# Cross-attention with a mixture of experts: the third and fourth gathers of rows and the fourth transpose move forward in their engines' order

## The edit

On GpSimd, in slot 6, the third gather moves from behind the subtraction for q (`low_q`) and the second `low_p` to directly behind the first `low_p`; the fourth gather moves from behind the scatter `add_rows(m, ..., 0)` to ahead of it. On SyncE, in slot 7, the fourth transpose moves from the end of the slot to its beginning, ahead of the load of x, the store of x1 and the copy of the maxima's rows. All instructions stay the same and the waits inside the moved functions too.

```diff
@@ SyncE
                     if soon and k == 6:
                         turn_rows(m1, 2)
+                    if soon and k == 7:
+                        turn_rows(m1, 3)
                     if k == 7 and on(i + 1):
                         load_x(i + 1)
                     if k == 7 and on(i - 2):
...
                     b, p = mtu(i, k - 1)
                     if k % 2 == 1 and on(b):
                         max_rows(b, p)
-                    if soon and k == 7:
-                        turn_rows(m1, 3)
@@ GpSimd
                 for k in range(8):
                     low_p(i, k, 0)
+                    if k == 6 and soon:
+                        gather(m1, par, 2)
                     if k == 0 and before:
                         add_rows(m - 1, par, 3)
...
                     if k == 2 and soon:
                         gather(m1, par, 1)
                     if k == 6 and soon:
-                        gather(m1, par, 2)
+                        gather(m1, par, 3)
                     if k == 6 and now:
                         add_rows(m, 1 - par, 0)
-                    if k == 6 and soon:
-                        gather(m1, par, 3)
                     if k == 7 and now:
                         add_rows(m, 1 - par, 1)
```

## The computation

```python
def reference(x, ctx_512, L0_ffn_router_w, L0_ffn_w1, L0_ffn_w2):   # x (64, 256, 1024), ctx (64, 256, 256)
    # attention: 32 query heads on 8 key/value heads of 32; q = layernorm(x), k = v = ctx
    scores = einsum("bkgsd,bktd->bkgst", qh, kh) / sqrt(32)
    x = x + einsum("bkgst,bktd->bkgsd", softmax(scores), vh)     # heads put back side by side
    # mixture of experts: 8 experts, two for each token
    xf = layernorm(x).reshape(-1, 1024)
    topk_vals, topk_idx = top_k(xf @ router_w.T, 2)
    x_sorted = xf[argsort(topk_idx.reshape(-1)) // 2]
    gate, up = split(ragged_dot(x_sorted, swapaxes(w1, 1, 2), counts), 2)   # w1 (8, 1408, 1024)
    y2 = ragged_dot(silu(gate) * up, swapaxes(w2, 1, 2), counts)            # w2 (8, 1024, 704)
    return x + (y2[inv] * exp_w[:, None]).reshape(T, 2, 1024).sum(axis=1)
```

## Baseline

| what | value |
|---|---|
| median of 3 runs | 9247.35 us (9239.3 to 9258.0) |
| profiled execution, its time | 9241.14 us |
| span of its profile | 9239.4 us |
| mean granted TensorE clock | 0.932 of full speed |
| PE busy (matmul) | 8189.3 us, 89% |
| DVE busy | 5039.0 us, 55% |
| ACT busy | 4569.7 us, 49% |
| POOL busy | 3679.6 us, 40% |
| line 644, transpose `e_xt<-e_xg`, SyncE queue | 220 issues, median 7.2 us to landing |
| line 1143, gather `e_xg<-xn_parts`, GpSimd queue | 220 issues, median 6.2 us to landing |

### Its profile

How to read it: one execution, slowest core, us unless ns; L and a number is a source line. 1 busy time by engine, 2 the same in 40 slices (tenths; PEclk the granted TensorE clock), 3 DMA queues, 4 the chain that set the end, 5 groups by cost and what they waited for, 6 DMA issues and landing times. The chain is left out here.

```text
span 9239.4 us, 205319 instructions
## 1 busy us (share of the span) xinstructions
PE 8189.3 (89%) x69220; PEld 4687.0 (51%) x69220; DVE 5039.0 (55%) x10628; ACT 4569.7 (49%) x7066; POOL 3679.6 (40%) x4975
## 2 busy tenths in 40 slices
PE   4455679999999999999999999999999999899999
PEld 3333345555555545555554555555555555367776
DVE  8768975555665555556555555555555565111111
ACT  3467765555555555555555555555555555111111
POOL 0056654444444444444444444444444444111111
PEclk7666679999999999999999999999999999999999
DMA  9965457776666777666677766667776676588886
GB/s 370 328 219 144 103 135 182 183 179 166 179 179 174 180 177 179 169 174 176 177 183 179 179 169 174 177 173 186 179 179 170 174 180 173 128 291 276 272 269 213
DMA packets 1579570, 1778.36 MB, mean 192 GB/s; under 512 B 1197128, under 2 KB 1217608, under 8 KB 1578576
## 3 DMA queue, kind: packets, MB, share of 16 engines
q1 hardware_dynamic: 1485552, 1479.33, 57.2%
q0 software_dynamic: 93152, 287.65, 12.7%
HBM read 1103.63 MB, written 407.16 MB: 164 GB/s over the span
## 5 line engine op out<-in xcount | busy, mean ns | idle before, releaser
L870 PE MATMUL e_y<-e_xt,e_w 128*128 128x512 f16 x14520 | 3607.5, 387 | 331.8 <-DMA e_xt<-e_xg 313.7
L1356 DVE TENSOR_REDUCE a_nmax<-a_mx 128x2 f32<-128x512 f32 x2048 | 1403.9, 687 | 2159.5 <-PE a_mx L765 2150.1
L1194 POOL TENSOR_TENSOR a_pl<-a_p,a_ph 128x512 f16<-128x512 f32 x1024 | 1235.2, 1207 | 3129.2 <-ACT a_ph L960 3129.0
L959 ACT ACTIVATE a_p<-a_sc,a_escale 128x512 f32<-128x512 f32 x1882 | 1300.8, 691 | 2364.8 <-PE a_sc L748 2256.2
L870 PEld LDWEIGHTS e_y<-e_xt,e_w 128*128 128x128 f16 x14520 | 1395.9, 99 | 1809.9 <-issue 458.8
L896 PE MATMUL e_y<-e_w,e_yt 128*128 128x512 f16 x7480 | 1809.5, 379 | 29.7 <-ACT e_yt L1043 29.3
L960 ACT ACTIVATE a_ph<-a_sc,a_escale 128x512 f16<-128x512 f32 x1882 | 1289.5, 685 | 0.9 <-issue 0.9
L896 PEld LDWEIGHTS e_y<-e_w,e_yt 128*128 128x128 f16 x7480 | 708.2, 97 | 782.1 <-issue 53.4
L765 PE MATMUL a_mx<-a_ks,a_qs 96*128 96x256 f16 x4096 | 853.1, 292 | 114.8 <-DVE a_nmax L1356 101.5
L748 PE MATMUL a_sc<-a_qs,a_ks 128*128 128x512 f16 x1882 | 743.0, 395 | 193.5 <-ACT a_ph L960 105.6
L1864 PE MATMUL h_y<-h_xt,h_w 128*128 128x256 f16 x6600 | 737.4, 274 | 79.5 <-DMA h_xt<-h_xg 41.9
(11 more groups left out here) (205 smaller groups left out, 9548.6 us busy)
## 6 DMA issues: line engine op xcount, KB each, us to landing
e_w<-w_parts SPq DMA_DIRECT2D x935, 512.0 KB, 4.5
h_w<-w_parts SPq DMA_DIRECT2D x425, 512.0 KB, 6.8
w_parts<-w_parts SPq DMA_DIRECT2D x136, 512.0 KB, 4.7
a_x<-in_x SPq DMA_DIRECT2D x64, 1024.0 KB, 6.3
a_xres<-in_x SPq DMA_DIRECT2D x64, 1024.0 KB, 6.1
out<-a_xres SPq DMA_DIRECT2D x64, 1024.0 KB
xn_parts<-a_xhl SPq DMA_DIRECT2D x64, 1024.0 KB
xn_parts<-e_xg SPq DMA_DIRECT2D x56, 1024.0 KB, 13.1
```

The source lines that it names most:

```text
L870: last = pe.matmul(Y[:, bank, :], w1r[:, t % RING, h, pw, :], xT[:, px, h, :], start=r == 0, stop=r == 3 * HT - 1)
L959: act.activation(PF[:, q, :], src, ACT.Exp, scale=escale[:, sp_:sp_ + 1])
L1194: pool.tensor_tensor(PL[:, kv % 2, q // 2, q % 2, :], PF[:, q, :], PH[:, kv % 2, q // 2, q % 2, :], ALU.subtract).then_inc(n["p_low"], 1)
L1356: dve.reduce_max(nmax[:, half, kv * G + 2 * gp:kv * G + 2 * gp + 2], MX[:, q % 2, :, :], AX.X, negate=True).then_inc(n["maxed"], 1)
```

## Timing with the edit

The edit saved 4.8% of the run time.

The kernel takes 8807.22 us (median of 4 runs, 8799.5 to 8816.8) against 9247.67 us before (9239.3 to 9258.0): a ratio of 0.9524, 95% interval 0.9507 to 0.9540, so 440 us less. The profiled execution took 8806.12 us, its span 8804.4 us.

What follows compares the result with a forecast made beforehand. TensorE was taken to set the pace, waiting for the transposed rows `e_xt`. Waits of 304 us plus about 115 us of half-speed clock sum to 419, taking 9247 to about 8828 us, range 8780 to 8910.

Steps and rivals of the forecast that it cites:

- What bounds the stretch: TensorE sets the pace, waiting longest for transposed rows `e_xt` before the first expert product: 303.9 us over 48 of 55 blocks.
- How much earlier the transpose goes: On SyncE, the fourth transpose is issued at about 5019.5 instead of 5032.2 in the step shown, 12.5 us earlier.
- How long the transpose takes: TensorE starts 10.7 us after the fourth transpose's issue; moved, it should be done about 5 us before TensorE asks.
- 304 us of waits: TensorE's waits on `e_xt` at the start of a step: nearly all 304 us should go.
- about 115 of clock: TensorE's half-speed stretch after the wait: half of 5.5 us lost in some 40 to 48 steps, about 115 us.
- The way to the other side: SyncE, held by the fourth gather, sends later transfers late; TensorE waits about 2 us more per step, 9350 us; slower 0.02.

## Looking back

### Why the prediction was right, and the term in it that was mis-sized

**The outcome.** Forecast 8828 us, range 8780 to 8910; measured 8807.22 us, 0.9524 of before. The main cause: the fourth DMA transpose of an expert block's rows, which SyncE issues, no longer queues behind the load of x and what is in flight with it, so it is done before TensorE wants the rows. With that one transpose moved ahead and the gathers left in their old order, the kernel takes 8792.23 us (0.9506 of before, 95% interval 0.9490 to 0.9522); with the gathers moved and the transpose left, 9238.19 us (0.9992, 0.9983 to 1.0002). The gathers' move shows no gain in either case.

**What bounds the stretch: right.** The prediction said that TensorE sets the pace and waits for one thing only, the transposed rows. Its wait on them between 1430 and 7980 us of the span fell from 303.9 to 1.4 us, no wait of its size took its place (the largest new one of the products on a transfer is 6.6 us in all, on expert weights), and with the transpose issued still later (into the next step) the wait rose by 191 us and the time by 199.

**How much earlier the transpose goes: right.** 12.5 us were forecast. TensorE asks for the rows when it has nothing else left ahead of the product that reads them; in the median the transpose is issued 15.82 us before that, where it was 3.12, so 12.7 us earlier. With SyncE's order changed alone it is issued 12.0 us before, and that suffices; the other 3.8 are the gathers' and buy nothing.

**How long the transpose takes: wrong in size.** The prediction took the 10.7 us from its issue to the product as the transpose's own time, and so expected it to be done about 5 us before TensorE asks. It landed 9.6 us before, 6.1 us after its issue (medians of single blocks). Much of the 10.7 was the traffic ahead of it. With the load of x and the store of x1 put behind the transpose, which stays behind the copy of the maxima's rows and is issued as late as before, the product starts 4.81 us after the issue instead of 9.25, and the kernel takes 8918.33 us (0.9659, 0.9641 to 0.9677). With the transpose issued 5 us earlier but still behind the load and the store, it is done no earlier, and the time is the same (0.9996, 0.9986 to 1.0007). Between the load and the store, 8.88 us before TensorE asks, it gains 0.24% (9213.73 us). So the place in SyncE's list counts by what data is in flight ahead of it, and here the load ahead of it is enough to keep the wait: the product then starts 15.4 to 15.5 us after the load's issue whether the store is in front of the transpose or behind it. The store in front and the load behind was not tried. GpSimd's scatter of that slot is not enough by itself: with load and store put behind, it is issued 5.2 us ahead of the transpose, as before, and has all but passed by then. The error lay on the safe side and did not reach the sum, and that was in part luck: by the prediction's reckoning, 5 us of earlier issue are 5 us of earlier rows, which the run behind the load and the store refutes. It came out because this change puts the transpose ahead of the load as well, a difference that the prediction did not make.

**The sum: right.** Forecast were 304 us of waits and about 115 of clock. The idle time ahead of these products fell by 317.0 us (page rows, 331.8 to 14.8), and TensorE's busy time for the same matmuls by 113.5 us (8189.3 to 8075.8). The waits are above the forecast mainly because six more blocks wait at the same product, 18.1 us in all, which the profile lists under "issue" and the prediction left out. The trace has a granted clock of 0.50, the 1.2 GHz level, behind waits of about 6 us, and after the change 1.00, the 2.4 GHz level, from 1430 to 7400 us.

**The way to the other side: it did not come.** The prediction named as the strongest way to a loss that SyncE, standing still for the fourth gather, sends the load of x, the store and the maxima's rows late. In the median the load goes out 9.22 us before TensorE asks, where it was 9.39, and the last of the maxima's rows 3.73 us, where it was 3.88, so as early within the step as before, to 0.2 us. In both kernels the load goes out 0.25 us (median) behind the end of GpSimd's subtraction for q, on which it waits, so the transpose fills time in which SyncE stood before that load anyway.

In the run with the transpose between load and store, fewer packets of SyncE's transpose started while GpSimd's scatter ran. The Trainium skill, "DMA: Bandwidth & Descriptors", "Issuing engines are not separate DMA queues", says that DMAs started by different engines run on the same 16 DMA engines and interleave. The packets agree: those of the transpose fell from 914 to 41 in a microsecond while the scatter's ran.

### What to carry to other kernels

When an engine waits for a DMA, compare the time from that DMA's issue to the end of the wait with the same DMA in a quiet place; if it is much longer there, ask what bytes were issued ahead of it, on its own queue and on others, not only what held its issue. Put the transfer that ends a wait ahead of those that nobody waits for as soon; here a transpose of 512 KB went ahead of a load and a store of 1 MB each. Changing its place behind the same two transfers gained nothing here, though it was issued 5 us earlier (0.9996 of before).

### What the runs showed of the hardware

- The clock's loss was the same for waits of 6 and of 10.5 us, and nearly none for 1.6 us. Over the first 10 us of each block between 1500 and 7900 us, the granted clock cost 109 us in 52 blocks before (median wait 6.1 us), 101 us in 50 blocks with the transpose in the next step (10.5 us), and 3.4 us in 53 blocks with load and store behind the transpose (1.6 us). That last kernel gained 315 us, where the waits of these blocks fell by 227 (316.0 to 88.9 in total): the rest is of the size of the clock's loss.
- The issue of a transpose does not cost SyncE a fixed time: that of the fourth took 1.7 us in the median with load and store behind it, 6.0 us before, and 11.1 us directly behind load and store.
